# Local attention layers: the next step's query-key projections issued between the score and value products

## The edit

The products of step `j + 1` are made in step `j`, for `j` from 0 to 2: products 0 and 1 after the third and the sixth of the eight groups of score products, products 2 and 3 ahead of the second and the fourth of the four groups of value products. Only step 0 still makes its own four at its head. At `j == 3` three feed-forward products that stood between scores and values stand ahead of the second, third and fourth group of value products. On ScalarE, `keep` 0 and 1 of the next step stand ahead of the exponentials and `keep` 2 and 3 behind them.

```diff
-                def scores():
+                def scores(between):
...
-                    ins.then_inc(s_made, 1)
+                            if 4 * g + s == 7:
+                                ins.then_inc(s_made, 1)
+                            if 4 * g + s in (2, 5):
+                                between((4 * g + s) // 3)
...
-                def weigh(j):
+                def weigh(j, between):
                     for g in range(2):
                         for a, v in enumerate((vb, va)):
+                            between(2 * g + a)
...
+                def ahead(t, j):
+                    if not prep or j == LPH:
+                        return
+                    if t == 0:
+                        if first:
+                            pe.wait_ge(w_in[j], l * 48 + 48)
+                        pe.wait_ge(v_kept, at.phase(j - 1))
+                    if t >= 2:
+                        pe.wait_ge(qk_kept[t - 2], at.phase(j))
+                    product(t, j)
+
+                def within_scores(i, j):
+                    if j + 1 < LPH:
+                        ahead(i, j + 1)
+
+                def within_weights(i, j):
+                    if j + 1 < LPH and i in (1, 3):
+                        ahead(2 + i // 2, j + 1)
+                    if j == 3 and i == 1:
+                        pe.wait_ge(xg_ready, at.item(-1))
...
+                        gate(0, 0)
+                    if j == 3 and i == 2:
+                        linear(0, 1)
+                    if j == 3 and i == 3:
+                        gate(1, 6)
...
-                        product(0, j)
-                        product(1, j)
+                    if prep and j == 0:
...
+                        ahead(0, j)
+                        ahead(1, j)
...
-                    if prep:
-                        pe.wait_ge(qk_kept[0], at.phase(j))
-                        product(2, j)
-                        pe.wait_ge(qk_kept[1], at.phase(j))
-                        product(3, j)
+                    if prep and j == 0:
+                        ahead(2, j)
+                        ahead(3, j)
...
-                        keep(0, j)
-                        keep(1, j)
+                        if j == 0:
+                            for t in range(TT):
+                                keep(t, j)
                         square(0, j)
-                        keep(2, j)
-                        keep(3, j)
...
+                    if prep and j + 1 < LPH:
+                        keep(0, j + 1)
+                        keep(1, j + 1)
                     if scoring:
                         for jh in range(2):
...
                             act.activation(part, part, ACT.Exp).then_inc(p_exp[jh], 1)
+                    if prep and j + 1 < LPH:
+                        keep(2, j + 1)
+                        keep(3, j + 1)
```

More of the change, by code:

```diff
@@ L1196, in join @@
                         .then_inc(w2_used[c], 1)
+                def ahead(t, j):
[16 more added lines that the diff above has]
+                        pe.wait_ge(xg_ready, at.item(-1))
+                        if not first:
+                            pe.wait_ge(f_in, l * 48 + 48)
+                        if prep:
+                            pe.wait_ge(v_kept, at.phase(j))
+                        gate(0, 0)
[3 more added lines that the diff above has]
+                        gate(1, 6)
                 if first:
@@ L1205, in body @@
                     scoring, weighing = lagged(j, prep)
-                    if prep:
[L1207 to L1213, removed]
-                        product(0, j)
-                        product(1, j)
+                    if prep and j == 0:
+                        pe.wait_ge(xa_in, n * 32 + 32)
+                        pe.wait_ge(hh_ready[1], at.item(-2))
+                        pe.wait_ge(ge_ready[2], at.item(-2))
+                        ahead(0, j)
+                        ahead(1, j)
                     if j == 0:
@@ L1278, in body @@
                         pe.wait_ge(q_kept, at.phase(j - 1))
[L1279 to L1288, removed]
+                        scores(lambda i: within_scores(i, j))
+                    else:
+                        for i in range(2):
+                            within_scores(i, j)
                     if weighing:
@@ L1292, in body @@
                         apart(pe, chip)
-                        weigh(j)
+                        weigh(j, lambda i: within_weights(i, j))
+                    else:
+                        for i in range(4):
+                            within_weights(i, j)
                     if j == 2:
```

## What the kernel has to compute

```python
q, k, v = split(x @ Wqkv)                # 16 heads of 64 channels
q, k = l2norm(q) * qs, l2norm(k) * ksc
q = q * cos * scale + rotate_half(q) * sin * scale
k = k * cos * inv + rotate_half(k) * sin * inv
sim = einsum('bhwie,bhwje->bhwij', q, k of this and the last window) * 8
out = einsum('bhwij,bhwje->bhwie', softmax(where(mask, -max, sim)), v) @ Wo
a, gate = split(layernorm(x) @ W1 + b1)
x = x + (a * gelu(gate)) @ W2 + b2
```

## The kernel as it stood

| | us |
|---|---|
| median of 3 runs | 7967.18 (7955.85 to 7973.55) |
| the profiled execution, time | 7966.18 |
| the profiled execution, span | 7964.4 |
| TensorE busy | 6435.9 (81%) |
| VectorE busy | 5195.0 (65%) |
| GpSimd busy | 3611.4 (45%) |
| ScalarE busy | 3404.5 (43%) |

### Its profile

One profiled execution on the slowest core, in us unless ns is written; L12 is line 12 of the kernel. 1 busy time (PEld: TensorE's weight loads), 2 busy tenths in 40 slices (PEclk: granted clock), 3 DMA queues, 4 the chain that ended last, 5 costly groups with the idle time before them and its releaser, 6 DMA issues. The chain is left out here.

```text
span 7964.4 us, 188310 instructions
## 1 busy us (share of the span) xinstructions
PE 6435.9 (81%) x77572; PEld 3646.7 (46%) x77834; DVE 5195.0 (65%) x7232; ACT 3404.5 (43%) x4465; POOL 3611.4 (45%) x2158
## 2 busy tenths in 40 slices
PE   5886888888888888888888888569786998588768
PEld 2333555555555555555555555322453333233333
DVE  3555777777777777777777776565783333766533
ACT  2333555555555555555555555100452332233212
POOL 2112666666666666667666666210450001233200
PEclk7998999989999899999999998655797999677779
DMA  1000111110111111011111100000000000000000
GB/s 41 1 1 21 33 28 30 40 28 27 35 32 29 29 38 28 27 37 33 28 29 38 28 27 23 1 4 0 12 5 25 0 0 4 1 1 1 1 10 11
DMA packets 94551, 157.47 MB, mean 20 GB/s; under 512 B 26036, under 2 KB 61005, under 8 KB 93031
## 3 DMA queue, kind: packets, MB, share of 16 engines
q1 hardware_dynamic: 93798, 145.68, 6.4%
HBM read 35.80 MB, written 2.10 MB: 5 GB/s over the span
## 5 line engine op out<-in xcount | busy, mean ns | idle before, releaser
L1560 POOL TENSOR_TENSOR l_rn<-l_ssm,minus_half 128x16 f32<-128x16 f32 x384 | 1218.2, 3172 | 188.9 <-DVE l_ssm L1364 183.4
L1354 DVE TENSOR_TENSOR l_t<-l_qk,l_rot 128x1024 f32<-128x1024 f32 x768 | 1139.9, 1524 | 239.5 <-ACT l_qk L1472 232.7
L1142 PE MATMUL bank<-l_wqk,l_xa 128*128 128x512 f32 x1536 | 939.4, 756 | 58.3 <-issue 57.9
L1566 POOL TENSOR_TENSOR l_t<-l_t 128x512 f32<-128x512 f32 x384 | 537.0, 1398 | 522.2 <-DVE l_t L1354 522.2
L1567 POOL TENSOR_TENSOR l_t<-l_t 128x512 f32<-128x512 f32 x384 | 676.2, 1761 | 0.0
L1371 DVE TENSOR_TENSOR l_t<-l_t,l_rn 128x1024 f32<-128x1024 f32 x384 | 623.9, 1625 | 76.2 <-POOL l_rn L1560 76.2
L1575 POOL TENSOR_TENSOR l_pb<-l_pb,l_rr 128x1024 f32<-128x1024 f32 x194 | 451.9, 2329 | 403.7 <-DVE l_rr L1395 389.8
L1142 PEld LDWEIGHTS bank<-l_wqk,l_xa 128*128 128x128 f32 x1536 | 348.3, 241 | 528.7 <-issue 407.2
L1472 ACT ACTIVATE l_qk<-bank 128x512 f32<-128x512 f32 x768 | 449.1, 595 | 319.7 <-PE bank L1142 314.6
L2898 DVE TENSOR_TENSOR cx_hm<-cx_rl,bank 128x512 f32<-128x512 f32 x288 | 198.1, 688 | 447.3 <-ACT cx_rl L2886 447.3
L1379 DVE TENSOR_REDUCE l_mx<-bank 128x8 f32<-128x512 f32 x386 | 248.2, 685 | 365.8 <-PE bank L1163 365.8
(11 more groups left out here) (532 smaller groups left out, 12898.4 us busy)
## 6 DMA issues: line engine op xcount, KB each, us to landing
l_vb<-l_va SPq DMA_DIRECT2D x192, 384.0 KB, 3.4
l_vb<-l_va SPq DMA_DIRECT2D x192, 96.0 KB, 3.2
l_wqk<-in_w_l_qk SPq DMA_DIRECT2D x48, 128.0 KB, 2.7
l_xa<-xT_all SPq DMA_DIRECT2D x48, 128.0 KB, 3.2
l_xa<-xT_all SPq DMA_DIRECT2D x48, 127.8 KB, 2.8
m0a_az<-in_c_alibi SPq DMA_DIRECT2D x4, 1024.0 KB
l_wv<-in_w_l_v SPq DMA_DIRECT2D x24, 128.0 KB, 3.7
l_wo<-in_w_l_o SPq DMA_DIRECT2D x6, 512.0 KB, 5.4
```

The costliest lines, as they stand in the source:

```text
L1142: pe.matmul(bank[:, t % 2, :], xa[:, t * P:(t + 1) * P], wqk[:, j, :], start=True, stop=True)\
L1354: ins = dve.tensor_tensor(per_head(to), per_head(qk[:, units, :]), table, ALU.mult)
L1560: pool.tensor_tensor(rn[:, h, :], ssm[:, h, :], chip.mhalf[:, 0:2 * LU], ALU.pow).then_inc(rn_ready[h], 1)
L1566: pool.tensor_tensor(t1[:, j % 2, units, lo], t1[:, j % 2, units, lo], t2[:, units, hi], ALU.add)
```

## Expected

The prediction took VectorE to bind the local layers, in turn with what feeds it, with GpSimd's chain capping the gain. 190 us gained less 80 us lost is 110 us, giving 7857 us, range 7730 to 7975 us.

## Timing with the edit

Change in run time: +1.7%.

The changed kernel took 8099.3 us (median of 4 runs, 8087.59 to 8116.1) against 7968.84 us before (median of 4 runs, 7955.85 to 7973.55): a ratio of 1.0168, with a 95% interval of 1.0146 to 1.019. It is slower by about 130 us. Its profiled execution took 8116.1 us, with a span of 8114.3 us.

A forecast was written before the change was run, and what follows sets the result against it.

The forecast's parts named there:

- The waits for the projections go: 190 us: Head of local-layer steps: with products and copies made one step early, 190 us of VectorE's 232.7 us wait goes.
- Of 270 us by which the scores come late, only 80 us stay: Two products inside the scores delay the maximum 1.88 us in three of four steps, 270 us; about 80 us stays.
- The first, 70 us since TensorE sits out its issue gaps inside a long product: Inside the scores: half of TensorE's issue gaps are absorbed by long products, some 70 us off the 270 us.
- The second, 70 us since TensorE reaches the scores earlier with no products in front of the key transposes: Ahead of the scores: TensorE arrives about 1 us earlier where products held it, 70 us off the 270 us.
- The third, 50 us since a late maximum is free where GpSimd's norms close the step: Steps ending on GpSimd: VectorE waits 1.44 us for norms, so a later maximum costs nothing; 50 us off.
- The other side that the forecast named: Scores: gaps stay, no earlier start, exponentials and values follow late; 270 against 190 us, 8045 us; slower by over 0.2%: 0.15.

## Looking back

### Why the prediction was wrong

**The outcome.** The change was forecast to bring 110 us (7857 us) and cost 130 us (8099.3 us, ratio 1.0168). The main cause is that large products were put inside the groups of small ones, where VectorE or the feed-forward chain waits for the group's last member. With both groups whole again, and the products still made a step early, the kernel took 7888.59 us, 0.9919 of before (0.9893 to 0.9946): undoing that placement is worth some 200 us (211 us by the medians, 202 us with each set against the runs of the kernel before beside it). The two products inside the scores are 114 us of it, the three feed-forward products among the value products 58 us, and 30 to 40 us show only when both are undone. A second cost lies beside it, and the placement brought part of it: the rotation now runs beside GpSimd's multiplication.

**The waits for the projections go: 190 us. Right.** VectorE's idle time ahead of the rotations fell from 239.5 to 10.2 us, by 229 us.

**Of 270 us by which the scores come late, only 80 us stay. This step failed.** VectorE's wait for the scores rose by 313 us, from 365.8 to 679.0 us: by 1.4, 2.9, 0.7 and 1.5 us a batch in steps 0 to 3 (a step is counted from its first rotation on VectorE to the next step's). The forecast took three reliefs off the 270 us.

- The first, 70 us since TensorE sits out its issue gaps inside a long product, came in about this size: the gaps in the scores fell from 139.7 to 8.1 us, and from first to last start the group of 128 score products grew by 1.2, 2.4 and 0.2 us in steps 0 to 2, 181 us in all, where 270 less 70 is 200 us. The largest part is step 1, where a group of 1.3 us now took 3.7 us.
- The second, 70 us since TensorE reaches the scores earlier with no products in front of the key transposes, was false: measured from the first rotation, the scores began at 9.0 us in step 0 before and after, at 9.7 us instead of 8.0 us in steps 1 and 2, and at 11.2 us instead of 8.1 us in step 3. What lets the scores begin in steps 1 and 2 is not TensorE's free time but ScalarE's query copy, which stands behind its second square, which waits for VectorE's first sum of squares. Making TensorE ready earlier moved nothing on that chain.
- The third, 50 us since a late maximum is free where GpSimd's norms close the step, was real: VectorE's idle time for the norms went from 76.2 us to nothing, and in step 1, which they had closed, the first maximum came 4.2 us later (9.6 to 13.7 us after the first rotation) while the step grew by 0.97 us.

With those 76 us taken off, 237 us more of waiting stay where 80 us were forecast. What the forecast had wrong is the start of the scores: it counted 70 us for an earlier one, and had nothing for a later one in steps 1 to 3.

**The other side that the forecast named.** It priced the case that issue gaps stay and nothing starts earlier at 8045 us, and gave 0.15 to a slower kernel. The sign was that of this case and half of its mechanism: nothing started earlier, but the issue gaps did go. The rotation's delay, below, was in neither.

**What the forecast did not have: the rotation beside GpSimd's multiplication.** In the kernel before, GpSimd's multiplication of the exponentials was over before the next step's rotation began, by 0.6, 1.0 and 2.1 us in the median ahead of steps 1, 2 and 3: in the batch read it was done at 2524.16, and the rotation of step 1, after a wait of 2.37 us, began at 2524.77. In the changed kernel it ended 1.84, 1.84 and 1.25 us after that start. The first rotation instruction of steps 1 and 2 takes 2.92 us instead of 1.21 us, by medians over the batches, that of step 3 2.33 us instead of 1.22 us, and the query copy and the scores of steps 1 and 2 come 1.7 us later. There are two reasons. Ahead of step 1 the wait for the projections is gone. Ahead of step 2 there was none; there the multiplication itself comes later, 18.9 us into step 1 instead of 16.4 us, since the scores of step 1 are late. With only the scores made whole again it started at 18.1 us and was over before the next rotation: the first rotation instruction of step 2 was back at 1.21 us, while that of step 1 stayed at 2.92 us.

With the multiplication cut to a sixteenth the changed kernel took 7870.16 us, 229 us less; the kernel before with the same cut took 7870.44 us, about 90 us less, since it is slowed by the multiplication chiefly at the scaling of one step in four. TensorE had 6.5 us to spare in the median between the end of the multiplication and the transposes that wait for it, so the cut acted through the overlap, and the excess of some 130 to 140 us is the overlap's. The Trainium skill, page "SBUF — State Buffer", section "Who interferes with whom", says that a VectorE instruction with two SBUF inputs contends with a GpSimd instruction that reads SBUF. The same section of the Trainium skill calls the shared ports an exclusive lock. This trace agrees: GpSimd's multiplication ended at 2494.41, and the pair of rotations that began beside it at 2492.57 took 1.7 us more than alone, which is that overlap of 1.84 us nearly whole.

**The two costs overlap.** Undoing the first turns the change into a gain (0.9919 of before), and without the second it costs nothing (0.989 with the multiplication cut, against 0.9882 for the kernel before so cut). They cannot be added up: with both groups whole, the first rotation instruction of steps 2 and 3 was back at 1.21 and 1.22 us, and only step 1 kept its 2.92 us and stayed longer than in the kernel before (20.54 against 19.35 us). So part of the 200 us is the second cost. What late scores cost by themselves is read in step 0, whose rotation never met the multiplication: with the scores whole it fell by 1.13 us, 54 us in 48 batches. For the other steps the split is not shown, since no run undid both.

**Step 3 and the clock.** Step 3 lost 3.45 us, more than the whole batch (2.75 us). TensorE, without its four products, stood idle for 2.33 us at its head, and its granted clock over the next 7 us was 0.52, near 1.2 GHz; its value projection there took about 3.4 us, where it had taken 1.96 us. With two products in that gap whose result nobody uses, the projection was back at 1.89 us and step 3 at 28.32 us instead of 29.50 us, but the kernel took 8083.01 us, 16 us less than the changed one, and the intervals of the two ratios overlap (1.0111 to 1.019 against 1.0146 to 1.019). The clock is a cost of that step and not the main cause. When step 3 got its own four products back, it took 27.19 us, and step 2 took 23.03 us instead of 20.91 us, with 8090.34 us in all: the loss moved to another step and stayed.

**TensorE's occupancy as a guide.** TensorE is the busiest engine by the profile (81%), and the forecast counted on filling its issue gaps. The Trainium skill, page "Perfetto Trace Analysis", section "Identifying the Most-Contended Engine", says that the engine with the highest occupancy should be worked on first, but warns that matmul busy time does not tell how close TensorE is to its limit. The warning is the part this trace bears out: the 81% stayed 81% while the kernel grew slower, and the issue gaps that the change took from TensorE were not what VectorE waited for.

### What to carry to other kernels

Before work is put inside a group of small products, look who waits for the last of the group: filler belongs behind the instruction that raises the semaphore, where here the same two products cost 114 us less. Late work also moves what other engines do behind it: here it moved GpSimd's multiplication beside the next rotation. Before a wait is taken away, look at what other engines do during it: the 2.4 us that VectorE lost to the projections ahead of one step were also the time in which GpSimd ran without it, and 1.7 us came back there as a slower instruction. And whether an engine that is ready earlier starts earlier is read from what its next instruction waits for last, not from its own idle time.

### What was not expected of the hardware

One rotation instruction beside GpSimd's multiplication took 2.92 us in place of 1.21 us, and the multiplication, which met the scaling first, 2.81 us in place of 1.90 us (the kernel before has it at 1.90 us where the scaling came second): each time the one that came later was the one that paid.

Added work of no use made a step shorter: two more products of TensorE in a gap of 2.33 us took the value projection of step 3 from about 3.4 to 1.89 us and step 3 from 29.50 to 28.32 us.

The time outside the local layers also moved: of the 150 us between the two profiled spans, the layers hold about 130 us, and 20 us are in the later capacity-routed expert layers, whose code is the same: they took 683 us instead of 663 us, at a granted clock of 0.94 instead of 0.97. Why the clock differed there is open.
